# The addition of bias and residual on GpSimd, cut into four operations of 128x256

## What was changed

The addition `res = res + bias` over 128x1024 float32 becomes four operations over 256 columns each. Each raises the semaphore `g_res` by one, so VectorE waits for four counts a chunk in place of one, still once a chunk.

```diff
                     gp.wait_ge(l_r[b % NR], 16 * (b // NR + 1))
-                    gp.tensor_tensor(res[b % NR][:, :], res[b % NR][:, :], bias[:, :], ALU.add).then_inc(g_res, 1)
+                    for q in range(4):
+                        r = res[b % NR][:, 256 * q:256 * q + 256]
+                        gp.tensor_tensor(r, r, bias[:, 256 * q:256 * q + 256], ALU.add).then_inc(g_res, 1)
...
                     if h == 0:
-                        dv.wait_ge(g_res, b + 1)
+                        dv.wait_ge(g_res, 4 * b + 4)
```

## What the kernel has to compute

```python
xn = _layernorm(x)
# attention: phi(z) = elu(z) + 1, state S and z carried along the tokens
S = S + phi_k[..., :, None] * v[..., None, :]
z = z + phi_k
out = (phi_q @ S) / (sum(phi_q * z) + EPS)
attn = out @ Wo.T + bo
# complex linear map
x_real, x_imag = split(xn)
out_real = x_real @ W_real.T - x_imag @ W_imag.T + bias_real
out_imag = x_real @ W_imag.T + x_imag @ W_real.T + bias_imag
y = x + attn + concatenate([out_real, out_imag])
```

## Where the time went without the edit

| | |
|---|---|
| times of three runs, us | 1312.53, 1507.16 (the median), 1529.42 |
| profiled execution, its own time, us | 1314.99 |
| its span on the slowest core, us | 1313.5 (all cores 1304.3 to 1313.5) |
| TensorE busy | 1209.7 us, 92% |
| VectorE busy | 817.0 us, 62% |
| ScalarE busy | 409.2 us, 31% |
| GpSimd busy | 311.9 us, 24% |
| granted TensorE clock, mean of each core | 0.995 to 0.999 |

### One profiled run, no edit

How to read it: one execution, slowest core, us unless ns; L and a number is a source line. 1 busy time by engine, 2 the same in 40 slices (tenths; PEclk the granted TensorE clock), 3 DMA queues, 4 the chain that set the end, 5 groups by cost and what they waited for, 6 DMA issues and landing times.

```text
span 1313.5 us, 23153 instructions; the slowest of 8 cores (1304.3 to 1313.5 us)
## 1 busy us (share of the span) xinstructions
PE 1209.7 (92%) x8416; PEld 569.9 (43%) x8416; DVE 817.0 (62%) x1543; ACT 409.2 (31%) x706; POOL 311.9 (24%) x217
## 2 busy tenths in 40 slices
PE   0068899999999999999999999999999999999998
PEld 0023444444444444444444444444444444444444
DVE  3046666666676666766666666667666667755654
ACT  1033423333333333233333333332333233322221
POOL 9972111211121122112211211221122112211231
PEclk9989999999999999999999999999999999999999
DMA  9955464455545444744555465446535653433243
GB/s 194 179 144 102 97 129 115 121 142 129 110 124 145 120 118 125 132 120 117 140 129 111 123 145 129 115 119 143 127 104 134 130 114 107 110 104 83 72 137 113
DMA packets 234047, 162.58 MB, mean 124 GB/s; under 512 B 206288, under 2 KB 206416, under 8 KB 233424
## 3 DMA queue, kind: packets, MB, share of 16 engines
q1 hardware_dynamic: 231120, 152.70, 47.8%
q0 software_dynamic: 2816, 8.39, 3.9%
HBM read 85.56 MB, written 33.55 MB: 91 GB/s over the span
## 4 chain that ended last, share of the span: by engine, by line
PE 83%; DVE 5%; DMA 5%; ACT 3%; issue 3%; SPq 0%; ACTq 0%; DVEq 0%
PE G L319 30%; PE G L327 18%; PE G L341 15%; PE G L337 7%; PE K L351 4%; DMA xfm<-xn 4%; PE C L360 3%; DVE esc L515 2%; PE C L375 2%; PE C L370 2%; PE S L386 2%; ACT esc L599 1%; DVE phk L516 1%; ACT xn L632 1%; ACT sbf L617 1%
## 5 line engine op out<-in xcount | busy, mean ns | idle before, releaser
L515 DVE TENSOR_SCALAR esc<-esc 128x512 bf16<-128x512 bf16 x256 | 103.5, 404 | 388.5 <-ACT esc L599 388.5
L319 PE MATMUL G<-xfm,wk_sb 128*128 128x512 bf16 x1024 | 245.4, 384 | 81.5 <-DMA xfm<-xn 71.8
L599 ACT ACTIVATE esc<-G 128x512 bf16<-128x512 f32 x256 | 152.1, 596 | 379.3 <-PE G L319 378.0
L319 PE MATMUL G<-xfm,wq_sb 128*128 128x512 bf16 x1024 | 243.2, 381 | 10.9 <-DVE phk L516 7.7
L237 POOL TENSOR_TENSOR xd<-xfm 128x512 bf16<-128x512 bf16 x64 | 73.8, 1153 | 755.0 <-PE K L351 754.7
L327 PE MATMUL G<-wv_sb,xfm 128*128 128x512 bf16 x1024 | 244.4, 382 | 2.2 <-DVE res L550 2.2
L341 PE MATMUL G<-wo_sb,afm 128*128 128x512 bf16 x1024 | 241.9, 379 | 0.0
L241 POOL TENSOR_TENSOR res<-res,bias 128x1024 f32<-128x1024 f32 x64 | 150.6, 2352 | 211.5 <-DMA res<-x 211.5
L319 PEld LDWEIGHTS G<-xfm,wk_sb 128*128 128x128 bf16 x1024 | 97.3, 99 | 203.6 <-issue 96.6
L525 DVE TENSOR_TENSOR sc<-C,mask 128x1024 bf16<-128x1024 f32 x128 | 155.5, 1215 | 5.1 <-PE C L360 5.1
L319 PEld LDWEIGHTS G<-xfm,wq_sb 128*128 128x128 bf16 x1024 | 96.9, 98 | 130.3 <-issue 20.5
(11 more groups left out here) (41 smaller groups left out, 801.1 us busy)
## 6 DMA issues: line engine op xcount, KB each, us to landing
xln<-x SPq DMA_DIRECT2D x64, 512.0 KB, 5.1
res<-x SPq DMA_DIRECT2D x64, 512.0 KB, 3.5
y<-res SPq DMA_DIRECT2D x64, 512.0 KB, 5.5
wk_sb<-wk POOLq DMA_DIRECT2D x8, 256.0 KB, 16.7
wq_sb<-wq POOLq DMA_DIRECT2D x4, 512.0 KB, 19.1
wv_sb<-wv POOLq DMA_DIRECT2D x2, 1024.0 KB, 23.6
wo_sb<-wo POOLq DMA_DIRECT2D x2, 1024.0 KB, 23.3
xfm<-xn SPq DMA_TRANSPOSE x64, 3.2
```

The costliest lines, as they stand in the source:

```text
L319: mm = pe.matmul(bank[:, :], w[:, i, kc, :], xfm[m % 3][:, kc, :], start=(kc == 0), stop=(kc == 7))
L515: dv.tensor_scalar(e[:, :], e[:, :], 1.0, None, ALU.min)._wait_ge(a_exp, n + 1).then_inc(d_min, 1)
L599: ac.activation(esc[n % 4][:, :], bank[:, :], AF.Exp)._wait_ge(p_qk, n + 1).then_inc(a_exp, 1)
```

## Measured

Change in run time: -0.69%.

| | before | after |
|---|---|---|
| lowest of the runs, us | 1312.53 | 1304.29 |
| profiled execution, its own time, us | 1314.99 | 1304.40 |
| spans of the eight cores, us | 1304.3 to 1313.5 | 1299.5 to 1302.9 |
| TensorE busy, slowest core | 1209.7 us, 92% | 1192.1 us, 91% (this trace lacks records, see below) |
| VectorE busy, slowest core | 817.0 us | 801.6 us |

The changed kernel takes 1304.89 us (median; 1304.29 to 1306.59). Its ratio to the kernel before is 0.9931, with a 95% interval of 0.9915 to 0.9948: 0.7% faster. The median of 1507.16 us that stands ahead of the prediction came from disturbed runs, which the ratio leaves out, so the gain is to be counted from about 1314 us and not from there.

The account below looks back on a forecast made before the run. The prediction took TensorE, busy 92% of the span, to bound the kernel. Of 9.4 us of waits for phi it took 8 as recovered: 1314 - 8 = 1306 us, with 1299 to 1316 us as the range.

Parts of the forecast that it names:

- The listed waits for phi, 9.4 us, are nearly all that the edit can give back, and I take 8 of them.: TensorE's waits for VectorE's second step of phi, 300 to 1300 us: 15 waits, 5.8 + 3.6 = 9.4 us, 8 recovered.
- The instruction seems to be held until GpSimd's operation ends.: VectorE's all-bf16 minimum, met by GpSimd's addition, took 1.70 us in place of 0.29; TensorE then idled 1.11 us.
- The hold would be at most about 0.6 us, 0.3 on average, and mostly vanish in slack.: VectorE's minimum behind one of four pieces: held at most about 0.6 us in place of up to 2.35, mostly absorbed.
- About 600 ns a piece, 2.4 to 2.6 us for the four.: GpSimd's addition, 2352 ns undivided: each of four pieces estimated at about 600 ns, together 2.4 to 2.6 us.
- cost follows length: GpSimd's operations: half the columns take half the time, from the 2352 ns addition and the 1152 ns subtraction.
- VectorE want the sum some 12 us later: VectorE's use of GpSimd's sum: wanted some 12 us later, so the semaphore's new count delays nobody.
- The strongest way to a slower kernel: GpSimd's pieces shut VectorE out; holds grow about 0.25 us in each of some 15 to 20 waits, giving 1318 us.
- within 2%: Whole kernel's time changes by at most 2% either way: chance 0.95; faster by more 0.02, slower by more 0.03.

## Review

### Why the forecast time held, and which step of its sum failed

**The cause.** The kernel became 0.7% faster (ratio 0.9931, interval 0.9915 to 0.9948) because VectorE's minimum, the first step of phi, was held behind GpSimd's addition until the running operation let go, and a piece lets go sooner than the whole. On core 4 the products of TensorE that wait for phi started 13.4 us late in all before and 4.8 us late after, measured against slots in which nothing is waited for, and its span fell by 9.4 us.

**"The listed waits for phi, 9.4 us, are nearly all that the edit can give back, and I take 8 of them."** This is the step that failed, though the sum came out: 1304.89 us lay 1.1 us from the 1306 forecast. The list of waits was taken for the whole delay, and it is too short. On the slowest core before, from 300 to 1300 us, the products started 12.4 us late in all, where 9.4 were listed: each listed wait is some 0.16 us too short, and delays of 0.3 us or less aren't listed. The share was too high in its turn: over the steady part on core 4 the pieces took away 8.5 of 13.4 us, under two thirds, and not 8 of 9.4. So the recoverable time was put too low and the share of it too high, and that the two nearly cancelled was luck. What was left could be had as well: with the addition undivided but begun behind the minimum, the products were 0.2 us late in all, and the kernel took 1302.17 us. Beside phi, the waits for the quotient on core 4 fell from 4.5 to 2.7 us, a term that the prediction didn't have.

**"The instruction seems to be held until GpSimd's operation ends."** Right, and it was the step that all hung on. Before, every minimum longer than 0.35 us in the steady part, 244 on eight cores, ended 0.15 to 0.16 us behind an addition. With the addition undivided but begun behind the minimum, no minimum from 200 to 1250 us on core 4 took over 296 ns, TensorE had no listed waits for phi in the steady part, and the kernel took 1302.17 us. With the addition undivided and let go by the product that feeds the minimum, the minimum, 1.26 us later, took 1.24 us in place of 0.29, and the kernel took 1345.59 us. Four pieces let go at that same point took 1302.90 us. The same pair with a fourth residual buffer gave 1343.38 and 1303.09 us. So meeting an undivided operation costs 40 us or more, and meeting four costs next to nothing, here where the minimum comes just as a piece ends.

**"The hold would be at most about 0.6 us, 0.3 on average, and mostly vanish in slack."** Right on the hold, and in part on the slack. The longest minimum after was 0.88 us, a hold of 0.59; on core 4 the 42 held ones lost 13.7 us together, 0.33 us each. The slack is small: where meetings were forced, a hold of 0.95 us made TensorE's product start 0.61 us late, so 0.34 us is free, and in some slots 0.12. So 4.8 of those 13.7 us still reached TensorE.

**"About 600 ns a piece, 2.4 to 2.6 us for the four."** This estimate was too low as well. A piece's record is 729 ns on average, and four take 2.78 to 2.86 us, because the pieces begin 0.68 to 0.70 us apart. By the records, a column costs (2352 - 729) / 768 = 2.11 ns and an operation 729 - 256 x 2.11 = 188 ns besides, so cutting one in four adds about half a microsecond. I had taken "cost follows length" from an operation of another type, the bf16 difference. It cost nothing, since GpSimd was busy 24% of the span before and 26% after. Nor did VectorE want the sum some 12 us later, as the prediction says, but about 32 us later in the steady part (core 1 before), so the new count delayed nobody all the more.

**The strongest way to a slower kernel, that GpSimd goes from piece to piece without letting VectorE in.** It didn't happen: minima were let in at each boundary.

**The range** of 1299 to 1316 us held the time, and within 2% was the likeliest case by far, as it came.

### What to carry to other kernels

Look for instructions of one engine whose duration is not constant: a minimum of 0.29 us that sometimes takes 2 is waiting inside its own record, where no list of waits shows it, and a neighbour's operation that ends with it is the suspect. If the neighbour has time to spare, either cut its operation so that the hold is less than the slack behind the held instruction, or start it behind that instruction with one wait; here the second did as well with no cut (1302.17 us against 1304.89). Take a list of waits as a floor: here the delay by the starts was 13.4 us where the list gave 9.5, and 4.8 us where it gave 0.7. The cost of such a meeting goes by who starts first, so a harmless change of order elsewhere can make it 2.5% dearer (1345.59 us).

### What the runs showed of the hardware that was not expected

- VectorE was let in a little before GpSimd's recorded end. Behind an undivided addition that ran from 710.32 to 712.67 us the minimum was done at 712.83; less its own 0.29 us, it began at 712.54, 0.13 us ahead. Amid four pieces it got in at about 0.58, 1.27 and 1.95 us behind the addition's start, 0.68 to 0.69 us apart (held minima of the run with four pieces and three buffers, core 4: start plus excess over 0.29 us).
- GpSimd paid almost nothing for letting it in: four pieces took 2.82 us with a minimum among them, and 2.78 us in slots without.
